# Four column groups for a narrow projection, with reordered and paced DMA issues and a last pass by pairs

**Profile.** The page is one execution under the profiler, slowest core; times in us unless marked ns, Lnnn a source line. Parts: engine busy times, 40 slices in busy tenths (PEclk is TensorE's granted clock), DMA queues, the critical chain, the costliest instruction groups (busy, mean ns, idle before and its releaser), DMA issues.

```text
span 2655.0 us, 48911 instructions
## 1 busy us (share of the span) xinstructions
PE 2483.1 (94%) x13442; PEld 2094.3 (79%) x13442; DVE 2207.0 (83%) x3740; ACT 2187.8 (82%) x4109; POOL 1998.0 (75%) x2185
## 2 busy tenths in 40 slices
PE   5668999999999999999999999999999999999987
PEld 4557888888888888888888888888888888887775
DVE  7999888897979889797988979889797988978631
ACT  4768889898988979798898988889898898988643
POOL 4777778787877877887787788778787887878622
PEclk8789999999999999999999999999999999999998
DMA  7532333332333333333233333324333333333232
GB/s 267 183 104 79 133 108 110 114 128 102 120 129 108 113 113 120 113 120 133 86 126 110 123 117 116 127 91 136 98 126 123 104 123 102 133 107 112 92 129 82
DMA packets 105502, 315.81 MB, mean 119 GB/s; under 512 B 11520, under 2 KB 28800, under 8 KB 104704
## 3 DMA queue, kind: packets, MB, share of 16 engines
q1 hardware_dynamic: 105152, 311.84, 34.4%
HBM read 294.49 MB, written 20.45 MB: 119 GB/s over the span
## 4 chain that ended last, share of the span: by engine, by line
PE 41%; DVE 23%; issue 15%; ACT 14%; POOL 5%; DVEq 1%; ACTq 0%; DMA 0%; POOLq 0%; SPq 0%
PE bank L1027 24%; DVE h L1290 13%; PE ysum L1060 7%; ACT decay L840 4%; POOL drive L626 3%; PE bank L966 3%; PE bank L1014 3%; ACT L692 2%; DVE raw_a L1241 2%; DVE bank L1174 1%; DVE bank L1203 1%; PE bank L1040 1%; PE bank L991 1%; PE bank L952 1%; PE bank L940 1%
## 5 line engine op out<-in xcount | busy, mean ns | idle before, releaser
L1290 DVE TENSOR_TENSOR_SCAN h<-decay,state,drive 128x256 f32<-128x256 f32 x2048 | 1378.9, 731 | 197.6 <-ACT decay L840 170.9
L626 POOL TENSOR_TENSOR drive<-b_all,du 128x512 f32<-128x512 f32 x1024 | 1307.4, 1288 | 275.6 <-DVE h L1290 273.1
L840 ACT ACTIVATE decay<-delta,a_neg 128x256 f32<-128x256 f32 x2048 | 876.1, 467 | 153.7 <-DVE h L1290 120.9
L1060 PE MATMUL ysum<-ident,h 128*128 128x128 f32 x4096 | 534.3, 277 | 75.7 <-DVE h L1290 59.5
L1060 PEld LDWEIGHTS ysum<-ident,h 128*128 128x128 f32 x4096 | 477.6, 143 | 137.9 <-DVE h L1290 71.9
L1027 PE MATMUL bank<-b_hi,ring 128*128 128x512 f32 x1024 | 413.9, 404 | 18.6 <-POOL b_lo L586 9.4
L586 POOL TENSOR_TENSOR a_lo<-raw_a,a_hi 128x1024 fp32r<-128x1024 f32 x128 | 305.2, 2386 | 155.5 <-ACT a_hi L812 140.0
L1027 PE MATMUL bank<-a_hi,ring 128*128 128x512 f32 x1024 | 407.4, 398 | 10.7 <-DVE u L1174 9.8
L1027 PE MATMUL bank<-b_lo,ring 128*128 128x512 f32 x1024 | 402.6, 393 | 0.0
L1027 PE MATMUL bank<-a_lo,ring 128*128 128x512 f32 x1024 | 400.2, 391 | 0.0
L1014 PE MATMUL bank<-fx,ring 128*128 128x512 f32 x1024 | 285.5, 414 | 15.9 <-DVEq L1231 6.1
(11 more groups left out here) (99 smaller groups left out, 3339.5 us busy)
## 6 DMA issues: line engine op xcount, KB each, us to landing
ring<-w_scratch SPq DMA_DIRECT2D x320, 512.0 KB, 3.2
b_all<-b_scratch SPq DMA_DIRECT2D x128, 512.0 KB, 5.1
ring<-w_scratch SPq DMA_DIRECT2D x64, 256.0 KB, 2.7
stage<-in_w_ffn SPq DMA_DIRECT2D x20, 512.0 KB, 9.7
w_scratch<-in_w_ffn SPq DMA_DIRECT2D x20, 512.0 KB, 10.7
xT<-in_x_t SPq DMA_DIRECT2D x32, 256.0 KB, 2.7
x_tok<-in_x SPq DMA_DIRECT2D x32, 256.0 KB, 5.1
xr_old<-xr_new SPq DMA_DIRECT2D x16, 512.0 KB, 4.2
```

Of the source, the lines that this page charges most:

```text
L626: nc.gpsimd.tensor_tensor(drive[:, j % PAIRS], b_all[:, st:st + 2, :], du[:, g:g + 1, :].broadcast_to([P, 2, T]), ALU.mult).then_inc(drive ...
L840: nc.scalar.activation(decay[decay_slot(t)][:, k], delta[:, g, :], ACT.Exp, scale=a_neg[:, g, st:st + 1]).then_inc(decay_done, 1)
L1060: mm = nc.tensor.matmul(ysum[:, g % 2, c, :], h[:, i % HS, k, c * P:(c + 1) * P], ident[:], start=(i % 8 == 0 and k == 0 and c == 0), stop ...
L1290: nc.vector.tensor_tensor_scan(h[:, i % HS, 2 * second + k, :], decay[decay_slot(t)][:, k], drive[:, j % PAIRS, k, :], state[:, b, g, st:s ...
```

**Timings so far.**

| | before |
|---|---|
| median of 3 runs | 2653.44 us (2652.9 to 2657.75) |
| profiled execution | 2656.75 us, span 2655.0 us |
| TensorE matmul busy | 2483.1 us (94%) |
| VectorE busy | 2207.0 us (83%) |
| ScalarE busy | 2187.8 us (82%) |
| GpSimd busy | 1998.0 us (75%) |
| mean granted TensorE clock | 0.977 |
| chain that ended last | TensorE 41%, VectorE 23%, issue 15%, ScalarE 14%, GpSimd 5% |

**Task.**

```python
xh, z = split(x @ W_in + b_in)                  # 256 -> 2 x 512
xh = silu(causal_conv4(xh) + conv_b)
B  = (xh @ W_x + b_x)[..., 16:]                 # 512 -> 16: the "B rows"
delta = softplus(xh @ W_dt + b_dt)              # 512 -> 512
h[t] = exp(delta[t] * A) * h[t-1] + delta[t] * B[t] * xh[t]   # 512 channels x 16 states
y  = (h.sum(states) + xh * D) * silu(z)
x  = layernorm(x + y @ W_out + b_out)
g  = silu(lin(x, w1)) * lin(x, w2)              # 256 -> 1024
g  = gelu(lin(g, h1)); g = gelu(lin(g, h2))     # 1024 -> 1024, twice
x  = layernorm(x + lin(g, w3))                  # 1024 -> 256
```

**Modification.** The 16 columns of W_x for B are padded with zeros to 32, and the 256 tokens are cut into four pieces of 64. Each piece is multiplied in a column group of its own (32 stationary columns, its output in 32 partitions of its own), and ScalarE takes all 128 partitions by 64 columns at once. Four DMAs instead of one store the rows. In SyncE's table the loads of B's rows for the second sequence move to half steps 27, 28 and 30 (from 34, 32 and 36), one load of x moves one half step later, and four ring refills move later; ScalarE's SP_IN of the first half moves three half steps earlier. At the start, the reloads and the copies of feed-forward weights wait until GpSimd has made the driving terms of their half step. In the last block, the second gelu of the second hidden layer goes by pairs of 128-row blocks, its last low part is made by VectorE, and the final normalisation is shared by ScalarE (first sequence) and VectorE (second).

```diff
-    ("XH", 0, 0): -27, ("YSUM", 0, 0): 20, ("Z", 0, 0): 9, ("SP_IN", 0, 0): -6,
+    ("XH", 0, 0): -27, ("YSUM", 0, 0): 20, ("Z", 0, 0): 9, ("SP_IN", 0, 0): -9,
...
-    ("LOAD_XT", 0): -36, ...
+    ("LOAD_XT", 0): -35, ...
-    ..., ("LOAD_B", 1, 0): 26, ("LOAD_B", 1, 1): 34, ("LOAD_B", 1, 2): 32,
-    ("LOAD_B", 1, 3): 36, ..., ("REFILL", 1): 90,
+    ..., ("LOAD_B", 1, 0): 26, ("LOAD_B", 1, 1): 27, ("LOAD_B", 1, 2): 28,
+    ("LOAD_B", 1, 3): 30, ..., ("REFILL", 1): 92,
-    ("REFILL", 12): 122, ("REFILL", 13): 122, ("REFILL", 14): 127,
+    ("REFILL", 12): 128, ("REFILL", 13): 128, ("REFILL", 14): 129,
...
-        w_b = sb("w_b", [P, G, NS])
+        w_b = sb("w_b", [P, G, 2 * NS])
-        b_rows = sb("b_rows", [NS, T])
+        b_rows = sb("b_rows", [P, T // 4])
...
+        def is_last(e):
+            return isinstance(e, int) and e == LAST
...
-                            sp.dma_start(b_scratch, b_rows[:]).then_inc(b_stored, 16)
-                            sp.wait_ge(b_stored, 16 * n + 16)
+                            for c in range(4):
+                                sp.dma_start(b_scratch[:, c * T // 4:(c + 1) * T // 4],
+                                             b_rows[2 * NS * c:2 * NS * c + NS, :]).then_inc(b_stored, 16)
+                            sp.wait_ge(b_stored, 64 * n + 64)
...
                     for i in reload(p, t):
                         sp.wait_ge(bits_put, i + 1)
+                        sp.wait_ge(drive_done, RELOAD_AT[i])
                         load_piece(i + STAGES)
...
                         if PERIOD * p + t in COPY_AT:
+                            sp.wait_ge(drive_done, PERIOD * p + t)
                             copy_chunk(COPY_AT.index(PERIOD * p + t))
...
             def take_b(e, b):
                 src = wait_full(act, e, ("BR", b))
-                wait(act, b_stored, 16 * (2 * e + b))
-                nc.scalar.activation(b_rows[:], src[:NS, 0:T], ACT.Identity, bias=b_b[:]
+                wait(act, b_stored, 64 * (2 * e + b))
+                nc.scalar.activation(b_rows[:], src[:, 0:T // 4], ACT.Identity, bias=b_b[:]
                                      ).then_inc(freed[BANK["BR", b]], 1)
...
+            def curve_pairs(e):
+                o0 = CURVED[-1][0]
+                for k in range(2):
+                    part = range(o0 + 2 * k, o0 + 2 * k + 2)
+                    wait_all_freed(act, e, [("H2", o) for o in part])
+                    both = raw_a[:, part[0]:part[0] + 2, :]
+                    nc.scalar.activation(both, both, ACT.Gelu).then_inc(curved[1], 1)
+                    act.wait_ge(curved[1], len(CURVED) * e + len(CURVED) + k)
+                    for o in part:
+                        nc.scalar.copy(a_hi[:, o, :], raw_a[:, o, :]).then_inc(high[2], 1)
+                act.preload_act_table_set(EXP_LN)
...
-                for c in range(2 * TB):
+                for c in range(TB if is_last(e) else 2 * TB):
                     part = xr_old[:, c // TB, c % TB]
                     nc.scalar.activation(part, part, ACT.Identity, bias=rs2[:, 4, c:c + 1],
...
                     for k in range(G):
-                        mm = nc.tensor.matmul(dst[:NS, 0:T], w_b[:, k, :], u[:, b, k, :],
-                                              start=(k == 0), stop=(k == G - 1))
+                        for c in range(4):
+                            mm = nc.tensor.matmul(dst[2 * NS * c:2 * NS * (c + 1), 0:T // 4], w_b[:, k, :],
+                                                  u[:, b, k, c * T // 4:(c + 1) * T // 4],
+                                                  start=(k == 0), stop=(k == G - 1),
+                                                  tile_position=(0, 2 * NS * c), skip_group_check=True)
...
                 dve.wait_ge(x1_moved, 16 * e + 16)
+                if is_last(e):
+                    dve.wait_ge(high[2], KH * e + KH)
+                    nc.vector.tensor_tensor(a_lo[:, KH - 2:, :], raw_a[:, KH - 2:, :], a_hi[:, KH - 2:, :].bitcast(F32),
+                                            ALU.subtract).then_inc(low_last, 1)
...
+            dve.wait_ge(rs_ready2, LAST + 1)
+            for c in range(TB):
+                nc.vector.tensor_scalar(xr_old[:, 1, c], xr_old[:, 1, c], rs2[:, 3, TB + c:TB + c + 1],
+                                        rs2[:, 4, TB + c:TB + c + 1], ALU.mult, ALU.add).then_inc(o_last, 1)
...
-        "w_b": rows_in(given["W_x"])[:, :, NS:],
-        "b_b": given["b_x"][NS:].reshape(NS, 1),
+        "w_b": _np.pad(rows_in(given["W_x"])[:, :, NS:], ((0, 0), (0, 0), (0, NS))),
+        "b_b": _np.tile(_np.pad(given["b_x"][NS:], (0, NS)), 4).reshape(P, 1),
```

More of the change, by code:

```diff
@@ L85 @@
 SP_AT = {
-    ("LOAD_XT", 0): -36, ("LOAD_XT", 1): 5, ("STORE_B", 0): -8, ("LOAD_B", 0, 0): -6, ("LOAD_B", 0, 1): -4, ("LOAD_B", 0, 2): -2,
+    ("LOAD_XT", 0): -35, ("LOAD_XT", 1): 5, ("STORE_B", 0): -8, ("LOAD_B", 0, 0): -6, ("LOAD_B", 0, 1): -4, ("LOAD_B", 0, 2): -2,
     ("LOAD_B", 0, 3): 0,
-    ("LOAD_X", 0): -40, ("STORE_B", 1): 26, ("LOAD_B", 1, 0): 26, ("LOAD_B", 1, 1): 34, ("LOAD_B", 1, 2): 32,
-    ("LOAD_B", 1, 3): 36, ("LOAD_X", 1): 0, "MOVE_X1": 111, "STORE": 167, ("REFILL", 0): 81, ("REFILL", 1): 90,
+    ("LOAD_X", 0): -40, ("STORE_B", 1): 26, ("LOAD_B", 1, 0): 26, ("LOAD_B", 1, 1): 27, ("LOAD_B", 1, 2): 28,
+    ("LOAD_B", 1, 3): 30, ("LOAD_X", 1): 0, "MOVE_X1": 111, "STORE": 167, ("REFILL", 0): 81, ("REFILL", 1): 92,
     ("REFILL", 2): 86, ("REFILL", 3): 99, ("REFILL", 4): 104, ("REFILL", 5): 104, ("REFILL", 6): 104,
     ("REFILL", 7): 105, ("REFILL", 8): 106, ("REFILL", 9): 108, ("REFILL", 10): 113, ("REFILL", 11): 115,
-    ("REFILL", 12): 122, ("REFILL", 13): 122, ("REFILL", 14): 127, ("REFILL", 15): 131, ("REFILL", 16): 135,
+    ("REFILL", 12): 128, ("REFILL", 13): 128, ("REFILL", 14): 129, ("REFILL", 15): 131, ("REFILL", 16): 135,
     ("REFILL", 17): 136, ("REFILL", 18): 137, ("REFILL", 19): 137, ("REFILL", 20): 140, ("REFILL", 21): 142,
@@ L236, in build @@
         w_dt = sb("w_dt", [P, G, DI])
-        w_b = sb("w_b", [P, G, NS])
+        w_b = sb("w_b", [P, G, 2 * NS])
         w_out = sb("w_out", [P, G, DM])
         vec = sb("vec", [P, sum(n for _, n in VECTORS)])
-        b_b = sb("b_b", [NS, 1])
+        b_b = sb("b_b", [P, 1])
         b_out = sb("b_out", [P, DM])
@@ L371, in build @@
         o_ready = sem("o_ready")
+        low_last = sem("low_last")
+        o_last = sem("o_last")
         o_stored = sem("o_stored")
@@ L530, in period @@
                     if e is not None:
-                        sp.wait_ge(o_ready, 2 * TB * e + 2 * TB)
+                        sp.wait_ge(o_ready, 2 * TB * e + (TB if is_last(e) else 2 * TB))
                         sp.sem_inc(sp_passed, 1)
                         for b in range(2):
+                            if is_last(e) and b == 1:
+                                sp.wait_ge(o_last, TB)
                             sp.dma_start(out[b, bass.ds(e * T, T), :].rearrange("(c p) d -> p c d", p=P),
@@ L583, in low_part @@
             def low_part(e, layer, k):
+                if is_last(e) and layer == 2 and k == KH // 2 - 1:
+                    return
                 lo, raw, hi = (b_lo, raw_b, b_hi) if layer == 1 else (a_lo, raw_a, a_hi)
@@ L801, in curve @@
                 raw = raw_b if layer == 1 else raw_a
+                if ends_in_pairs(e, layer, k):
+                    curve_pairs(e)
+                    return
                 part = CURVED[k]
@@ L806, in curve, with ends_in_pairs @@
                 away[0] = True
+            def ends_in_pairs(e, layer, k):
+                return is_last(e) and layer == 2 and k == len(CURVED) - 1
+            def curve_pairs(e):
[9 more added lines that the diff above has]
+                act.preload_act_table_set(EXP_LN)
+                away[0] = False
             def curved_high(e, layer, o):
@@ L1032, in out_part @@
                     dst = [claim(e, ("W3", t)) if j == 0 else bank[BANK["W3", t]] for t in range(2)]
-                    pe.wait_ge(low[2], KH * e + 2 * j + 2)
+                    if is_last(e) and j == 3:
+                        pe.wait_ge(low_last, 1)
+                    else:
+                        pe.wait_ge(low[2], KH * e + 2 * j + 2)
                     wt = weights(e, CHUNKS - 4 + j)
```

**After the run.** Run time went up by 1.7%.

| | before | after |
|---|---|---|
| median of 4 runs | 2654.49 us (2652.9 to 2657.75) | 2699.86 us (2695.77 to 2703.9) |
| ratio | | 1.0169, 95% interval 1.0153 to 1.0185 |
| TensorE busy | 2483.1 us (94%) | 2467.2 us (91%) |
| mean granted clock | 0.977 | 0.966 |
| blocks of instructions fetched on queue q8 | 135 (2.21 MB) | 148 (2.42 MB) |

The changed kernel is 45 us slower, while TensorE is busy for 16 us less.

The account below looks back on a forecast made before the run. The prediction took TensorE to set the pace in mid-span. From 2653.4 us it subtracted 22 us for the B projections and 2 us for the end, giving 2629 us, range 2608 to 2658.

Parts of the forecast that it names:

- TensorE sets the pace, so 80% of what it is spared leaves the span, 22 us: Mid-span: TensorE busy 150.62 of 155 us; B projections save 0.88 us times 32, 28 us, of which 80% counts, 22 us.
- The four groups run side by side, a projection takes about 0.95 us: B projection: 32 records in four overlapping column groups leave eight rounds; 0.95 us instead of 1.83, saving 0.88 us each.
- 0.5 us that the forecast added for issue and for the array's shape: B projection: estimated extra for issuing four times as many instructions and changing the array's shape, 0.5 us each.
- 0.44 us for the rounds: B projection: eight rounds of 64 columns at 0.055 us each, 0.44 us.
- Strongest on the other side: the groups do not overlap, and it takes 2664 us: B projection: 32 serial records take 1.76 us plus 0.5 us issue, adding 13 us in all; 2664 us; chance of slower 0.14.
- the end's 2: Kernel's end: halved gelu, shared subtraction and split last normalisation together save 2 us.
- The last gelu by pairs, the shared subtraction and the split normalisation are worth 2 us: Kernel's end: first pair 0.9 us earlier, second subtraction on VectorE, normalisation of about 2 us halved; together 2 us.
- The order of loads and the pacing count as nothing, with 3 us either way: New order of loads and pacing at the start: counted as zero, with 3 us either way.

**Why the prediction was wrong.**

**The main cause: the loop moved in TensorE's instruction stream.** The prediction put at nothing where code stands; that is the first step that failed, and the largest. The column groups lengthen each B projection by 48 instructions, seven projections stand in the unrolled code ahead of the loop, and so the loop's first instruction moved by 80 places (modulo 256) in a stream that is fetched in packets of 16384 bytes, about 256 instructions. Now the jump back lands 16 instructions before what the runs mark as a border of such packets. TensorE runs those 16, stands still for 3.7 to 4.8 us once in each period, and then works at a granted clock of 0.50 for 3.4 to 6.8 us.

The changed kernel took 2699.86 us; with 32 do-nothing instructions at the start of TensorE's program, and nothing else changed, it took 2646.67 us. So the place cost 53 us; the change lost 45 us against the kernel before, and all of it but the place gained 8. The kernel before, moved to the same place by 80 such instructions, rose from 2655 to 2733.51 us with nothing of the change in it. The packets on the instruction queue q8 count it too: 135 in the kernel before, 148 in the changed kernel, 137 with those 32 instructions, 147 in the kernel before in the bad place. That is about one more for each of the 11 jumps back, and in each of them one packet moved inside the hole. The Trainium skill, page "Runtime: NRT & Kernel Launch", section "Instruction fetch mechanics", says that instructions come in 16 KiB blocks of 256 instructions and that a taken branch to a block that is not at hand must wait for it. The packet size of 16384 bytes agrees. The rule would put the stop at the branch; in this trace TensorE stood 0.76 us there and 4.34 us 16 instructions behind it.

**"TensorE sets the pace, so 80% of what it is spared leaves the span, 22 us": wrong, the second step that failed.** The forecast read 150.62 busy of 155 us as a bound. The column groups did spare TensorE 1.25 us a projection, 40 us over 32 projections. With the loop in a harmless place the kernel took 2646.67 us with them and 2643.82 us without them, so they gained nothing that can be measured. Each saving ended at the next PSUM bank, one of four buffers that the projections and the feed-forward products share: 1.28 us for VectorE's gated product, 0.78 us for ScalarE's copy of the B rows, together 2.06 of the 2.5 us spared in a period. From 300 to 2400 us TensorE's listed waits stood at 46.0 us without the groups and at 78.8 us with them, so they grew by about all that the groups had spared it. Leaving out three quarters of the projection, with one group, gave 2640.68 us, no measurable gain either. TensorE at 97% was busy but not alone in front: VectorE and ScalarE, at 87% each, run fixed orders tied to it by those banks, and at both places they were the last to arrive.

**"The four groups run side by side, a projection takes about 0.95 us": the mechanism right, the size too careful.** Thirty-two records of 64 columns took 0.65 us where eight of 256 had taken 1.90 us, 2.9 times faster, with no gap on either side in the timeline. Of the 0.5 us that the forecast added for issue and for the array's shape, by a guess, at most 0.21 us is there beyond its 0.44 us for the rounds. The Trainium skill, page "TensorE: Matmul & The Clock Gate", section "Part 3: Packing small matmuls — row/col tiling", gives 2.38 times for three column tiles of 512 columns; with four tiles of 64 columns this trace lies above it.

**"Strongest on the other side: the groups do not overlap, and it takes 2664 us": the wrong reason.** The groups overlapped, and the loss was larger than this rival allowed. (Its own terms, 32 times 0.43 us less the end's 2, give 2665.)

**"The last gelu by pairs, the shared subtraction and the split normalisation are worth 2 us": the right sign, but too small.** From the start of the last scan to the end the trace shows 153.7 us before and 149.1 us after, so 4.6 us. The gelu, the casts and GpSimd's subtraction, 5.4 us of the chain that ended last, are no longer in it, where the forecast had them 0.9 us shorter; the last normalisation went from 2.1 to 1.1 us, as forecast.

**"The order of loads and the pacing count as nothing, with 3 us either way": too small.** With the B projection alone put back, the kernel took 2643.82 us against 2655.06 for the kernel before, 11 us less, of which the forecast had only the end's 2. The profiled executions of the two lie further apart, 18.5 us in their spans, and show where: 5.0 us less up to the fifth block's first scan, 6.0 us less over the ten periods behind it, and 7.1 us less behind the last scan. TensorE's idle time at the jump fell with it, from 16.1 to 6.9 us in 11 rounds. Which edit did it, the pacing, SyncE's table or ScalarE's SP_IN, was not tried and stays open.

From the forecast of 2629 us to the 2700 measured there are thus 53 us for the loop's place, about 25 for column groups that gave nothing instead of 22, and about 9 back from the rest of the change; the kernel before was itself nearer to 2655 than to 2653.4.

**Still open:** why the same place costs the kernel before 78 us, the changed kernel 53, and the changed kernel with one group 60 (2643.82 to 2704.33). In the first the dip of the clock lasts 10.2 us a period and the jump itself waits 2.72 us in the round shown; what lengthens them was not tried.

**What to carry to other kernels.**

When a change alters how many instructions an engine has ahead of or in a loop, look first at the loop's start in that engine's timeline. Idle time on "issue" that recurs once per round and breaks a group of like instructions, with more packets on an instruction queue and one of them moving inside the gap, points to the place of the code and not to the work. A few do-nothing instructions ahead of the loop tell the two apart. And before counting a saving on a busy engine, look up who frees the next buffer behind it and when: here a share of 97% did not make the engine the bound, and a run with the work simply left out priced the saving.

**What the runs showed of the hardware.**

- A jump that landed 16 instructions before the border of a 16384-byte packet of instructions, as far as the stop marks the border, cost TensorE a stop of 2.7 to 5.1 us behind those 16, in three kernels (the changed kernel, the kernel before moved by 80 instructions, and the changed kernel with one group moved by 80) and in each of their 11 rounds. Jumps that landed 96 or 180 before a border or 16 behind one had no such stop.
- In the changed kernel one packet of instructions moved inside each of these stops, and TensorE went on 1.2 to 1.6 us after it had landed.
- After such a stop the granted clock was 0.50 for 3.4 to 10.2 us. In the changed kernel these dips add up to 61 us at half the clock, which accounts for the fall of the mean from 0.977 to 0.966.
- Float32 matmuls in four column groups overlapped: 32 records of 64 columns took 0.65 us, where 8 records of 256 columns took 1.90 us.
